# One-layer language-model tower on eight cores: the token bias row spread by TensorE, and the end bias added by accumulating DMAs

### What does this kernel compute?

```python
h = take(weight.T, tokens) + tok_bias                   # 8 x 2048 tokens, 256 wide
x = layernorm(h)
B_t = x @ WB.T + bB;  Delta = softplus(x @ Wd.T + bd);  A = -softplus(A_log)
dA = exp(A * Delta);  dB = (dA - 1) / (A + EPS) * B_t
Ct = cumprod(dA) shifted by one;  s = cumsum(dB / (Ct + EPS))
h = h + (Ct * Ct * s) @ Wo.T + bo
y = layernorm(h) * g1 + b1n
y = gelu(y @ ternary(w1).T + b1)                        # 1024 wide
y = layernorm(y) * g2 + b2n
h = h + y @ ternary(w2).T + b2
```

### Which lines change?

The token bias is loaded as one row (1 KB) and TensorE spreads it over the 128 partitions with two matmuls against a row of ones, into the PSUM banks `T[1]` and `X[1]`; the laying copies and `add_token_bias` read it there. Two waits keep the banks from their next users until then. The plain loads come in another order and other parts, and the gathers in another order. `add_end` leaves VectorE: GpSimd issues four DMAs, each of which adds `end_bias_b`, read four times over, to a quad of `E` in SBUF. Four of the 32 `u_hi` tiles go from ScalarE to VectorE, and the orders of all four engines are rewritten.

```diff
 
-HI_ACT = ((0, 0), (0, 4), (0, 5), (0, 1), (0, 2), (0, 3), (0, 6), (0, 7), (1, 0), (1, 1), (1, 2), (1, 3), (1, 5),
-          (1, 7), (1, 6), (1, 4), (2, 1), (2, 0), (2, 3), (2, 2), (2, 5), (2, 6), (2, 7), (2, 4), (3, 0), (3, 3),
-          (3, 2), (3, 1), (3, 5), (3, 4), (3, 7), (3, 6))
-HI_DVE = ()
+HI_ACT = ((0, 0), (0, 1), (0, 2), (0, 6), (0, 5), (0, 4), (0, 3), (0, 7), (1, 0), (1, 1), (1, 2), (1, 3), (2, 1),
+          (1, 4), (2, 0), (1, 5), (2, 3), (2, 2), (2, 4), (2, 5), (3, 1), (2, 7), (3, 0), (3, 3), (3, 2), (3, 5),
+          (3, 6), (3, 7))
+HI_DVE = ((1, 6), (1, 7), (2, 6), (3, 4))
...
-        tok_bias_b = sb("tok_bias_b", [P, D])
-        rows_b = sb("rows_b", [P, 2, D])
-        bo_b, b2_b = rows_b[:, 0, :], rows_b[:, 1, :]
+        tok_row = sb("tok_row", [1, D])
+        bo_rows = sb("bo_rows", [PARTS, D])
+        b2_b = sb("b2_b", [P, D])
...
-            sp.dma_start(tok_bias_b[:, :], tok_bias.partition_broadcast(P)).then_inc(bias_in, 16)
+            sp.dma_start(tok_row[:, :], tok_bias).then_inc(bias_in, 16)
             sp.dma_start(col[:, :], cols).then_inc(cols_in, 16)
-            sp.dma_start(w1_f[:, :, :], w1_t.rearrange("(k p) n -> p k n", p=P)).then_inc(w1_in, 16)
+            sp.dma_start(bo_rows[:, :], att_bias.partition_broadcast(PARTS)).then_inc(bo_in, 16)
+
+            def first_weights(i):
+
+                part = slice(i * HID // W1_PARTS, (i + 1) * HID // W1_PARTS)
+                sp.dma_start(w1_f[:, :, part], w1_t.rearrange("(k p) n -> p k n", p=P)[:, :, part]).then_inc(w1_in, 16)
+
+            def second_weights(i):
+
+                part = slice(i * KH // W2_PARTS, (i + 1) * KH // W2_PARTS)
+                sp.dma_start(w2_f[:, part, :], w2_t.rearrange("(k p) n -> p k n", p=P)[:, part, :]).then_inc(w2_in, 16)
+
+            first_weights(0)
+            sp.wait_ge(gathered[0], 16)
+            first_weights(1)
             sp.dma_start(mat[:, :], mats).then_inc(mats_in, 16)
-
             sp.wait_ge(gathered[1], 16)
-            sp.dma_start(rows_b[:, :, :], rows.partition_broadcast(P)).then_inc(rows_in, 16)
-            for i in range(W2_PARTS):
-                part = slice(i * KH // W2_PARTS, (i + 1) * KH // W2_PARTS)
-                sp.wait_ge(gathered[3 + i], 16)
-                sp.dma_start(w2_f[:, part, :], w2_t.rearrange("(k p) n -> p k n", p=P)[:, part, :]).then_inc(w2_in, 16)
+            second_weights(0)
+            sp.wait_ge(gathered[2], 16)
+            second_weights(1)
+            sp.wait_ge(gathered[3], 16)
+            second_weights(2)
+            sp.wait_ge(gathered[4], 16)
+            second_weights(3)
+            sp.wait_ge(gathered[5], 16)
+            sp.dma_start(b2_b[:, :], end_row.partition_broadcast(P)).then_inc(b2_in, 16)
...
+            def add_end(q):
+
+                pool.wait_ge(xn2_done, q + 1)
+                pool.wait_ge(bias_done, 2)
+                nc.gpsimd.dma_start(out=E[:, q * QT:(q + 1) * QT, :],
+                                    in_=end_bias_b[:, :].unsqueeze(1).broadcast_to([P, QT, D]),
+                                    accum_op=ALU.add).then_inc(end_added[q], 16)
...
-            gather(1); gather(3); gather(0); gather(4); gather(2); gather(5); gather(8); gather(7); gather(6)
-            gather(9); gather(10); gather(11); gather(12); gather(13); gather(14); gather(15)
-            inverse_deviation2(0, 4); inverse_deviation2(4, 4); inverse_deviation2(8, 4); inverse_deviation2(12, 4)
-            square_mean(0); hidden_scales(0); square_mean(1); hidden_scales(1); square_mean(2); hidden_scales(2)
-            square_mean(3); hidden_scales(3)
+            gather(0); gather(1); gather(4); gather(2); gather(3); gather(5); gather(6); gather(7); gather(8)
+            gather(9); gather(10); gather(11); gather(13); gather(12); gather(14); gather(15)
+            inverse_deviation2(0, 4); inverse_deviation2(4, 4); inverse_deviation2(8, 4); add_end(0)
+            inverse_deviation2(12, 4); add_end(1); square_mean(0); hidden_scales(0); square_mean(1); hidden_scales(1)
+            add_end(2); square_mean(2); hidden_scales(2); add_end(3); square_mean(3); hidden_scales(3)
...
             def lay_bias(q):
 
-                act.wait_ge(bias_in, 16)
+                act.wait_ge(bias_ps1, 1)
                 nc.scalar.copy(E[:, q * QT:(q + 1) * QT, :],
-                               tok_bias_b[:, :].unsqueeze(1).broadcast_to([P, QT, D])).then_inc(bias_laid_a, 1)
+                               T[1][:, 0:D].unsqueeze(1).broadcast_to([P, QT, D])).then_inc(bias_laid_a, 1)
...
-            softplus_of_a(); lay_bias(1); weight_sums(0); lay_bias(2); rough_deviation1(0, 2); rough_deviation1(2, 2)
-            lay_bias(3); round_weights(0); copy_xt(0); input_term(0); rough_deviation1(4, 2); decay_input(0)
-            decay_input(1); rough_deviation1(6, 2); softplus_part(0); step_decay(0); input_term(1); weight_sums(1)
...
+            softplus_of_a(); lay_bias(1); lay_bias(2); lay_bias(3); weight_sums(0); round_weights(0)
+            rough_deviation1(0, 2); rough_deviation1(2, 2); rough_deviation1(4, 2); copy_xt(0); weight_sums(1)
+            input_term(0); rough_deviation1(6, 2); decay_input(0); decay_input(1); input_term(1); softplus_part(0)
+            round_weights(1); rough_deviation1(8, 4); decay(0); copy_xt(1); step_decay(0); normalise1(8, 4)
...
             def add_token_bias(t):
 
-                dve.wait_ge(bias_in, 16)
+                dve.wait_ge(bias_ps2, 1)
                 dve.wait_ge(gathered[t], 16)
-                nc.vector.tensor_tensor(E[:, t, :], E[:, t, :], tok_bias_b[:, :], ALU.add).then_inc(first_biased, 1)
+                nc.vector.tensor_tensor(E[:, t, :], X[1][:, 0:D], E[:, t, :], ALU.add).then_inc(first_biased, 1)
 
...
-            def add_end(q):
-
-                dve.wait_ge(bias_done, 2)
-                e = E[:, q * QT:(q + 1) * QT, :]
-                nc.vector.tensor_tensor(e, e, end_bias_b[:, :].unsqueeze(1).broadcast_to([P, QT, D]),
-                                        ALU.add).then_inc(end_added, 1)
...
-                dve.wait_ge(end_added, g + 1)
+                dve.wait_ge(end_added[g], 16)
...
             def lay_bias():
 
-                dve.wait_ge(bias_in, 16)
+                dve.wait_ge(bias_ps2, 1)
                 nc.vector.tensor_copy(E[:, 2:QT, :],
-                                      tok_bias_b[:, :].unsqueeze(1).broadcast_to([P, QT - 2, D])).then_inc(bias_laid_v, 1)
+                                      X[1][:, 0:D].unsqueeze(1).broadcast_to([P, QT - 2, D])).then_inc(bias_laid_v, 1)
 
...
-            lay_bias(); attention_constants(); column_parts(); weight_scale(0); add_token_bias(0); add_token_bias(1)
...
-            low_hidden(1, 2); stats2(7); add_end(0); centre(0, 2); low_hidden(1, 3); aggregate2(3); add_squares(1, 1)
-            low_hidden(1, 4); normalise2(3); low_hidden(1, 5); centre(0, 3); low_hidden(1, 6); add_squares(1, 2)
-            variance(0); add_squares(1, 3); low_hidden(1, 7); add_end(2); centre(1, 0); low_hidden(2, 0); low_x(3)
-            low_hidden(2, 1); low_hidden(2, 2); finish(0, 0); finish(0, 1); low_hidden(2, 3); finish(0, 2)
...
-            variance(3); finish(2, 2); finish(2, 3); add_end(3); finish(3, 0); finish(3, 1); finish(3, 2)
-            finish(3, 3)
...
+            gains(); lay_bias(); attention_constants(); column_parts(); attention_bias(); weight_scale(0)
+            add_token_bias(0); add_token_bias(1); stats1(0, 2); stats1(2, 2); aggregate1(0, 2); aggregate1(2, 2)
+            inverse_deviation1(0, 2); inverse_deviation1(2, 2); normalise1(0, 2); normalise1(2, 2); stats1(4, 2)
+            aggregate1(4, 2); clip(0); inverse_deviation1(4, 2); normalise1(4, 2); stats1(6, 2); aggregate1(6, 2)
...
+            variance(0); add_squares(1, 3); high_hidden(1, 6); low_hidden(1, 5); low_hidden(1, 6); high_hidden(1, 7)
+            finish(0, 0); low_hidden(1, 7); low_hidden(2, 0); centre(1, 0); add_squares(2, 1); low_x(3); centre(1, 1)
+            low_hidden(2, 1); finish(0, 1); finish(0, 2); low_hidden(2, 2); low_hidden(2, 3); high_hidden(2, 6)
+            low_hidden(2, 4); centre(1, 2); finish(0, 3); centre(1, 3); add_squares(2, 2); add_squares(2, 3)
+            variance(1); low_hidden(2, 5); add_squares(3, 1); low_hidden(2, 6); high_hidden(3, 4); low_hidden(2, 7)
+            finish(1, 0); low_hidden(3, 0); centre(2, 0); finish(1, 1); low_hidden(3, 1); low_hidden(3, 2)
+            centre(2, 1); centre(2, 2); centre(2, 3); variance(2); finish(1, 2); low_hidden(3, 3); low_hidden(3, 4)
+            add_squares(3, 2); low_hidden(3, 5); low_hidden(3, 6); low_hidden(3, 7); add_squares(3, 3); finish(1, 3)
+            finish(2, 0); centre(3, 0); centre(3, 1); centre(3, 2); finish(2, 1); centre(3, 3); variance(3)
+            finish(2, 2); finish(2, 3); finish(3, 0); finish(3, 1); finish(3, 2); finish(3, 3)
...
+            def widen_bias():
+
+                pe.wait_ge(bias_in, 16)
```

(68 more changed lines are left out.)

60 lines of the change are left out of this document (14 added, 46 removed).

### What does the profiler show before the change?

How to read it: one execution, slowest core, us unless ns; L and a number is a source line. 1 busy time by engine, 2 the same in 40 slices (tenths; PEclk the granted TensorE clock), 3 DMA queues, 4 the chain that set the end, 5 groups by cost and what they waited for, 6 DMA issues and landing times.

```text
span 149.7 us, 2097 instructions; the slowest of 8 cores (145.3 to 149.7 us)
## 1 busy us (share of the span) xinstructions
PE 110.1 (74%) x628; PEld 73.3 (49%) x628; DVE 122.2 (82%) x332; ACT 108.2 (72%) x166; POOL 43.9 (29%) x48
## 2 busy tenths in 40 slices
PE   6501007704989928969999999998899999999900
PEld 6401006404747223413455666865478676968800
DVE  4051489999989869999288979997999999999991
ACT  3047157689997799996989998899599897964000
POOL 6068888985000300003000050006070003052050
PEclk9965555585796895556999999999999999999995
DMA  0498997655000000000000000000000000450036
GB/s 12 96 347 134 183 167 121 117 73 78 15 4 0 2 0 0 0 0 0 0 0 0 4 0 0 0 4 2 2 2 0 4 0 0 140 145 0 0 125 156
DMA packets 6347, 7.24 MB, mean 48 GB/s; under 512 B 768, under 2 KB 5760, under 8 KB 6336
## 3 DMA queue, kind: packets, MB, share of 16 engines
q1 hardware_dynamic: 4224, 5.01, 12.2%
q0 software_dynamic: 2112, 2.10, 9.8%
HBM read 5.00 MB, written 2.10 MB: 47 GB/s over the span
## 4 chain that ended last, share of the span: by engine, by line
DVE 33%; PE 18%; ACT 18%; issue 11%; DMA 8%; POOL 7%; DVEq 1%; SPq 1%; POOLq 0%; ACTq 0%
DVE u_lo L733 9%; DVE acc L749 6%; PE X L1000 6%; DMA col<-cols 4%; PE H L1031 4%; PE T L956 4%; DMA E<-table,idx 4%; DVE E L790 3%; POOL rs L351 2%; POOL s_rs L365 2%; DVE st L577 2%; DVE xn L614 2%; DVE xn L620 2%; ACT u_hi L477 1%; PE X L1016 1%
## 5 line engine op out<-in xcount | busy, mean ns | idle before, releaser
L468 ACT ACTIVATE gf<-H,b_eff,gelu_scale 128x512 f32<-128x512 f32 x32 | 24.3, 776 | 5.8 <-PE H L1031 5.4
L1031 PE MATMUL H<-x_hi,t 128*128 128x512 f16 x64 | 25.8, 403 | 1.2 <-ACT gf L468 1.2
L1031 PE MATMUL H<-x_lo,t 128*128 128x512 f16 x64 | 25.8, 403 | 0.0
L341 POOL DMA_INDIRECT E<-table,idx x14 | 22.9, 1636 | 7.9 <-DVE E L796 4.4
L956 PE MATMUL T<-ident,xn 128*128 128x128 f32 x64 | 10.9, 326 | 19.1 <-DVE xn L614 16.3
L733 DVE SCALAR_TENSOR_TENSOR u_lo<-gf,g_s,u_hi 128x512 f16<-128x512 f32 x32 | 23.2, 742 | 0.0
L477 ACT ACTIVATE u_hi<-gf,g_s 128x512 f16<-128x512 f32 x32 | 21.7, 720 | 0.3
L348 POOL TENSOR_SCALAR rs<-mv 128x4 f32<-128x4 f32 x4 | 2.0, 494 | 59.8 <-DVE mv L582 59.8
L956 PEld LDWEIGHTS T<-ident,xn 128*128 128x128 f32 x64 | 8.9, 167 | 21.6 <-DVE xn L614 17.1
L487 ACT ACTIVATE sq<-gf 128x1024 f32<-128x1024 f32 x16 | 16.5, 1052 | 0.2
L1063 PE MATMUL O<-t,u_hi 128*128 128x258 f16 x64 | 15.0, 274 | 0.0
(11 more groups left out here) (156 smaller groups left out, 248.3 us busy)
## 6 DMA issues: line engine op xcount, KB each, us to landing
out<-E SPq DMA_DIRECT2D x3, 512.0 KB, 3.6
sq<-w_t SPq DMA_DIRECT2D x1, 1024.0 KB, 8.9
acc<-w_t SPq DMA_DIRECT2D x4, 256.0 KB, 4.4
mat<-mats SPq DMA_DIRECT2D x1, 384.0 KB, 9.7
E<-table,idx POOLq DMA_INDIRECT x16, 4.8
rows_b<-rows SPq DMA_DIRECT2D x1, 256.0 KB, 5.0
out<-E SPq DMA_DIRECT2D x1, 256.0 KB, 2.9
out<-E SPq DMA_DIRECT2D x2, 128.0 KB, 2.7
```

The source lines that it names most:

```text
L341: nc.gpsimd.indirect_dma_start(out=E[:, t, :], out_offset=None, in_=table, in_offset=where, compute_op=ALU.add).then_inc(gathered[t], 16)
L468: nc.scalar.activation(gf[:, m, :], H[m % 2][:, :], ACT.Gelu, scale=gelu_scale[:, :], bias=b1_eff[:, m:m + 1]).then_inc(gelu_done, 1)
L1031: last = nc.tensor.matmul(H[m % 2][:, :], t1[:, k, m * P:(m + 1) * P], x[:, g % 2, k, :], start=(k == 0 and x is x_hi), stop=(k == KD - 1 ...
```

### How fast was the old version?

| what | value |
|---|---|
| time, median of 3 runs | 150.71 us (150.05 to 151.34) |
| profiled execution: time, span of the slowest core | 151.38 us, 149.7 us |
| spans of the eight cores | 145.3 to 149.7 us |
| busy, whole span: PE, DVE, ACT, POOL | 110.1 (74%), 122.2 (82%), 108.2 (72%), 43.9 us (29%) |
| shares of the chain that ended last | DVE 33%, PE 18%, ACT 18%, issue 11%, DMA 8%, POOL 7% |
| DMA `E<-table,idx`, 16 issues, median to landing | 4.8 us |
| DMA `out<-E`, 512 KB each, median to landing | 3.6 us |
| DMA `idx<-tokens` (8 KB), `col<-cols` (15.5 KB), `tok_bias_b<-tok_bias` (128 KB), to landing | 1.6, 6.7, 5.9 us |

### What happened to the run time?

The kernel now needs 4.0% less time.

The kernel after takes 145.11 us (median of 4 runs, 144.28 to 146.59), the one before 151.03 us beside it. The ratio is 0.9602, with a 95% interval of 0.9549 to 0.9655: 4.0% faster. The profiled execution took 145.25 us, its slowest core 143.5 us (before: 149.7 us).

What follows compares the result with a forecast made beforehand. The prediction took GpSimd's bias-delayed gathers to bound the start, and nearly full VectorE and ScalarE, with TensorE's matmuls at 15.00 of 15 us, the feed-forward part. 150.7 - 1.5 - 2 + 0.5 = 147.7 us, range 144.3 to 151.3.

Steps and rivals of the forecast that it cites:

- 1.5 us at the start by earlier gathers: Start: 14 gathers run from about 7.5 us; of 2.7 us gained on the gathers, 1.5 us was taken for the end.
- 2 us in the feed-forward part by work taken off VectorE: Feed-forward part: VectorE loses 4.9 us of `add_end`, gains four `u_hi`; net 2.5 us off VectorE, 2 us taken.
- 0.5 us lost at the end to the last accumulating DMA: End: accumulating DMAs run beside the other work, but the last one can cost the end about 0.5 us.
- 2.7 us gained at the last of them: Start: 14 gathers end near 32.8 us, where 15 gathers from 8.36 us end near 35.5 us.
- The discount for waits and for a full TensorE: Feed-forward part: some of VectorE's net 2.5 us sits in waits and TensorE is full from 80 to 95 us; 2 us taken.
- Priced at 0.6 us each: Feed-forward part: each of four `u_hi` moved to VectorE costs it 0.6 us, estimated from a half-width pass of 0.41 us.
- The feared case: Each 512 KB accumulating DMA keeps GpSimd about 6 us, last scales wait: about 152.5 us; slower by over 1% had 0.14.

### Why was the prediction right in the time and wrong in its sizes?

The change made the kernel 4.0% faster, 145.11 us after 151.03. The forecast was 147.7 us, with a range that holds the result, from three terms: 1.5 us at the start by earlier gathers, 2 us in the feed-forward part by work taken off VectorE, and 0.5 us lost at the end to the last accumulating DMA. The direction was right, and so was VectorE's work as the source of the gain in the second half; the other steps were off. The start gained by a way that was not forecast, and both gains were forecast at less than half their size, so there is luck in the hit.

**The main cause: work taken out of VectorE's way, in an order that does not wait.** The feed-forward part is measured from the start of the first gelu to the start of the last `u_lo`. The four passes that add the end bias took 4.9 us of VectorE, 3.65 us of it in this stretch. Put back into the kernel after, and nothing else changed, they lengthened the stretch from 67.6 to 72.15 us, and the time was 149.79 us beside 150.61 us for the kernel before. In the start the new order of calls and loads made the gain: with the start of after and all the rest of before, the first gelu came at 61.95 us, after 64.80, and the time was 148.24 us beside 150.61. Part of that order is that sixteen small one-time passes of VectorE (the split of the attention bias into parts, the gains) stand in the first 13 us, in which VectorE waits for data. Put back among the first tiles, they moved the first gelu from 61.55 to 66.50 us and the ratio to before from 0.9602 to 0.9851. That is more than the start had gained, as they then stood ahead of statistics that the kernel before took first; so they are a needed part of the new start, and their share is open.

**The start by earlier gathers: the step that failed.** The prediction had the row spread at 6 to 7 us, 14 gathers from 7.5 us, and 2.7 us gained at the last of them. The matmuls stand behind TensorE's warm-up, and reading the row from PSUM makes the laying copy slower: 0.69 us for 128x512 against 0.43 us from SBUF. By the Trainium skill, "VectorE: DVE Perf Modes", section "Why PSUM operands drop a tier", an fp32 operand in PSUM holds a VectorE operation at its base rate; the two durations agree. The gathers that need a laid bias started at 8.6 us and the last was 1.1 us earlier (34.25 to 33.17 us). The 2.7 us also counted 15 gathers of 1.81 us each for the kernel before, and one of them needs no laid bias and took 1.28 us. More than that, the median core's start did not wait for gathers: with the bias spread by the old DMA in the new order, the last gather was another 1.15 us earlier and the first gelu came at the same 61.55 us. The new way of the row alone, in the old order, made the kernel slower, 1.0112 (1.0044 to 1.0179). In the new order it seems to be worth 1.3%, but by another way: with the old DMA three cores waited 6.9 to 7.5 us for the scale of the first weights, and the kernel took 0.9731 of before (0.9659 to 0.9802) and not 0.9602. The start gained 3.25 us, twice the forecast, by what the prediction did not price: the order of the calls and loads.

**VectorE in the feed-forward part: right mechanism, term too small.** Forecast 2 us, measured 4.85 us on the median core. Two things are in that number. First, TensorE's clock: with the new start and the feed-forward part of before, the stretch was 71.10 us in place of 72.45, so 1.35 us came with the new start, and the prediction had no term for it. Second, the feed-forward part itself, 71.10 to 67.60 us. Its two halves do little alone. On cores with the full clock the old order took 70.9 us with the passes and 69.6 us without (the DMAs alone in the kernel before; 0.9961 of its time, 0.9916 to 1.0005); the new order took 70.9 us with them and 67.6 us without. The discount for waits and for a full TensorE fitted the old order, whose VectorE then had 8.1 us of idle time in the stretch, 3.0 us of it in one wait for TensorE's bias row of the end. The new order takes that wait away, and then nearly all of the 3.65 us shows.

**Four `u_hi` moved to VectorE.** Priced at 0.6 us each against the gain; the pass took 0.48 us. The move did nothing that can be seen: with the four back on ScalarE the kernel took 144.76 us, 0.9553 of before (0.9496 to 0.9610).

**The accumulating DMAs.** The feared case was 6 us of GpSimd for each. The trace has 1.33 to 1.39 us, less than a gather's 1.64 us mean, and 5.5 us from issue to landing. The last was issued at 131.04 us on the slowest core, landed near 136.5 us, and the passes that need it began at 139.29 us, behind the scales. So the 0.5 us for the end were not lost to it. The 0.95 us that the last stretch gave back are not a DMA's either: they were there with the end bias on VectorE too (12.05 us, where before had 11.10). By the Trainium skill, "DMA: Bandwidth & Descriptors", section "Anatomy of one DMA — SWDGE (gpsimd) path", a DMA from GpSimd takes about 2.0 us and its bytes over 436 GB/s; by that an estimate for 512 KB is 3.2 us. These accumulating ones, SBUF to SBUF, took 5.5 us, and the measurement decides.

**What stays open.** How the 3.25 us of the start divide among its moves: the second weights' preparation early, alone in the old order, gave 1.0047 (0.9994 to 1.0101), and late in the new order cost more than the whole gain, in part through a wait of its own. That is consistent with the small passes having made the room for it, which was not tried as a pair. It is also open whether the broadcast of 128 KB delays the first weights, as one profile suggests, and where the last stretch lost its 0.95 us.

### What carries over to other kernels?

Take work off the engine that sets the pace, but look first whether its order has waits in the same stretch: where VectorE already stood idle for 6.5 us, taking the passes off it was worth at most 0.8% of the time and left it idle for 8.1; in an order without its longest wait the same passes were worth 3.3 us and more. One-time preparation on three partitions costs as much as real work when it stands between the first tiles; put it where the engine waits for its first data. A transfer that lands sooner is worth nothing until the next engine's queue is ready to use it. And look at every core: medians of the stages were alike in two kernels whose slowest cores were 1.8 us apart.

### What did the runs show of the hardware?

TensorE's granted clock was part of the gain. From 65 to 70 us core 1 of the kernel before had this (stretch, its length, us busy and number of instructions of PE, PEld, DVE, ACT and POOL, then granted clock, DMA share and GB/s; PEld is TensorE's weight load):

```profile
65.00:70.00 5.00, 3.83 (x14) 1.42 (x14) 4.89 (x19) 4.20 (x7) 1.32 (x2) 0.53 0.00 0
```

and of the kernel after this:

```profile
65.00:70.00 5.00, 5.00 (x22) 2.23 (x21) 4.83 (x14) 4.16 (x8) 0.91 (x2) 1.00 0.00 0
```

The granted clock was 0.53, near the lower level of 1.2 GHz, with TensorE idle for 1.2 of the 5 us; after, it was 2.4 GHz throughout, with no idle time. In the same execution of the kernel before, core 0 had the full clock in these 5 us, and its stretch from the first gelu to the last `u_lo` was 70.9 us, where the other seven, at 0.50 to 0.83, took 72.2 to 72.6 us. With the start of after and the feed-forward orders of before, all eight cores had the full clock in these 5 us and took 70.9 to 71.3 us. So 1.35 of the 4.85 us go with a clock that is full sooner, and they came with the new start and not with the new feed-forward order.

The clock also made the passes dearer when they were put back on VectorE. TensorE was then idle for 0.6 to 0.7 us between 120 and 130 us on every core. On six cores the granted clock of one of these two pieces of 5 us was 0.66 to 0.82, and their stretches were 72.1 to 72.8 us; on the other two it stayed at 1.00, and their stretches were 70.9 and 71.0 us. Core 1, whose stretch was 72.1 us, had this:

```profile
120.00:125.00 5.00, 4.34 (x28) 3.05 (x28) 4.79 (x10) 3.40 (x5) 2.52 (x2) 0.70 0.00 0
```

and core 5, whose stretch was 71.0 us, this:

```profile
120.00:125.00 5.00, 4.33 (x39) 3.50 (x39) 4.79 (x9) 3.71 (x6) 2.75 (x3) 1.00 0.00 0
```

With the same idle time one core kept the full clock and the other had 0.70 of it, with 28 matmuls in place of 39. Why the two differ is not shown. The kernel after, fed without a gap, shows 1.00 in every 10 us from 80 to 130 us on core 1.
